# Later preparation of the sine weights and a new slot order in a fused attention and trigonometric layer

**Trace summary.** One profiled execution on the slowest core, in us unless ns is written; L12 is line 12 of the kernel. 1 busy time (PEld: TensorE's weight loads), 2 busy tenths in 40 slices (PEclk: granted clock), 3 DMA queues, 4 the chain that ended last, 5 costly groups with the idle time before them and its releaser, 6 DMA issues.

```text
span 2677.2 us, 47088 instructions; the slowest of 8 cores (2659.3 to 2677.2 us)
## 1 busy us (share of the span) xinstructions
PE 2554.7 (95%) x16752; PEld 1547.1 (58%) x16752; DVE 1399.7 (52%) x2796; ACT 973.8 (36%) x2189; POOL 534.2 (20%) x676
## 2 busy tenths in 40 slices
PE   7899999999999998999999999999999999999998
PEld 6556565657565756565656566666654444444443
DVE  5544444444454544444545454444546466766675
ACT  4433242424242424242433333333434234433333
POOL 0112121222222222212222222121213111111111
PEclk9999999999999998999999999999999999999999
DMA  7112121212121212112121212121261655555563
GB/s 255 64 32 65 33 64 32 64 35 61 40 56 40 56 40 77 51 56 64 33 64 33 71 27 70 41 67 44 64 189 41 211 142 123 132 138 140 150 150 75
DMA packets 261654, 213.50 MB, mean 80 GB/s; under 512 B 178224, under 2 KB 227632, under 8 KB 260400
## 3 DMA queue, kind: packets, MB, share of 16 engines
q1 hardware_dynamic: 261424, 210.49, 29.0%
HBM read 117.64 MB, written 50.33 MB: 63 GB/s over the span
## 4 chain that ended last, share of the span: by engine, by line
PE 83%; DMA 5%; DVE 4%; issue 3%; POOL 2%; ACT 2%; SPq 1%; DVEq 0%; ACTq 0%; POOLq 0%
PE pb L907 19%; PE pb L292 18%; PE pb L367 13%; PE pb L333 12%; PE pb L432 7%; PE pb L509 6%; PE pb L473 5%; PE pb L703 3%; DMA r_sb<-thb 2%; PE pb L567 2%; DMA x<-r_sb 1%; POOL r_sb L394 1%; DVE stats L449 1%; SPq L59 1%; DMA r_sb<-phb 1%
## 5 line engine op out<-in xcount | busy, mean ns | idle before, releaser
L292 PE MATMUL pb<-xth,wreg 128*128 128x256 bf16 x3840 | 713.8, 278 | 0.0
L461 POOL TENSOR_SCALAR p_sb<-p_sb,stats 128x384 f32<-128x384 f32 (+2 forms) x512 | 357.2, 709 | 1377.6 <-DVE stats L457 821.1
L452 ACT ACTIVATE p_sb<-pb,stats 128x384 f32<-128x384 f32 (+2 forms) x512 | 287.4, 562 | 835.9 <-DVE stats L449 805.4
L292 PE MATMUL pb<-xtl,wreg 128*128 128x256 bf16 x1920 | 533.2, 278 | 0.0
L292 PEld LDWEIGHTS pb<-xth,wreg 128*128 128x128 bf16 x3840 | 381.6, 99 | 120.6 <-issue 70.2
L447 DVE TENSOR_TENSOR pb<-pb,mask_s 128x256 f32<-128x256 f32 (+1 forms) x512 | 209.9, 410 | 294.9 <-PE pb L432 294.7
L367 PE MATMUL pb<-wreg,aoh 128*128 128x512 bf16 x1024 | 309.8, 379 | 0.0
L333 PE MATMUL pb<-wreg,xth 128*128 128x512 bf16 x1024 | 305.0, 379 | 4.0 <-ACT q_sb L311 2.6
L432 PE MATMUL pb<-k_sb,q_sb 64*128 64x384 f32 (+2 forms) x1408 | 233.9, 433 | 74.7 <-ACT p_sb L452 74.7
L449 DVE TENSOR_REDUCE stats<-pb 128x1 f32<-128x384 f32 (+2 forms) x512 | 272.8, 533 | 54.6 <-DVE pb L447 2.3
L482 DVE COPY pt_sb<-pb 128x384 f32<-128x384 f32 (+2 forms) x256 | 135.4, 529 | 197.2 <-PE pb L473 196.9
(11 more groups left out here) (109 smaller groups left out, 3141.6 us busy)
## 6 DMA issues: line engine op xcount, KB each, us to landing
x_sb<-x SPq DMA_DIRECT2D x64, 512.0 KB, 5.3
r_sb<-x SPq DMA_DIRECT2D x32, 512.0 KB, 6.0
x<-r_sb SPq DMA_DIRECT2D x32, 512.0 KB, 2.7
wreg<-x SPq DMA_DIRECT2D x32, 512.0 KB, 7.7
y<-wreg SPq DMA_DIRECT2D x64, 256.0 KB, 2.7
trig<-o_sb SPq DMA_DIRECT2D x64, 128.0 KB, 2.0
sums<-o_sb SPq DMA_DIRECT2D x32, 256.0 KB, 3.4
wreg<-trig SPq DMA_DIRECT2D x4, 2048.0 KB, 19.8
```

Of the source, the lines that this page charges most:

```text
L292: e.matmul(bank[b][:, 0:256], a, r, start=s, stop=z)
L452: texp = ac.inc(lambda e, e2=e2, pu=pu, sc=sc: e.activation(pu, sc, AF.Exp, bias=stats[:, col + e2:col + e2 + 1], scale=1.0, accum_out=sta ...
L461: tok["p", e2, qs] = po.inc(lambda e, e2=e2, pu=pu: e.tensor_scalar(pu, pu, stats[:, col + 4 + e2:col + 5 + e2], 1.0, op0=ALU.mult, op1=AL ...
```

**Starting point.**

| what | before |
|---|---|
| time, median of 3 executions (lowest to highest) | 2694.57 us (2693.46 to 3006.41) |
| the profiled execution's own time | 2678.75 us |
| its span, on the slowest core (core 1) | 2677.2 us |
| spans of the 8 cores | 2659.3 to 2677.2 us |
| PE busy | 2554.7 us, 95% |
| DVE, ACT, POOL busy | 1399.7, 973.8, 534.2 us |
| mean granted PE clock, core 1 | 0.980 of full speed |
| 90 to 250 us: PE busy, granted clock | 148.67 of 160 us, 0.97 |
| 250 to 1010 us: PE busy, granted clock | 729.95 of 760 us, 0.98 |
| 1010 to 1710 us: PE busy, granted clock | 666.51 of 700 us, 0.97 |
| 1710 to 1830 us: PE busy, granted clock | 115.42 of 120 us, 0.97 |
| 1830 us to the end: PE busy, granted clock | 824.11 of 847 us, 0.99 |

**Reference program.**

```python
# x: 16 sequences x 2048 x 1024, float32; 16 heads of 64; window 256
def attn(x, wq, wk, wv, wo):              # sliding window: blocks of 256 queries
    q, k, v = proj(wq), proj(wk), proj(wv)        # x @ w.T, split in blocks and heads
    k2 = concat(previous block of k, k); v2 = likewise
    s = einsum(q, k2) / 8                         # masked to the last 256 keys
    return (softmax(s) @ v2) @ wo.T
def ffn(x, theta, phi, theta_noise, phi_noise):
    real = x @ cos(theta + theta_noise)
    imag = x @ sin(phi + phi_noise)
    return sqrt(real * real + imag * imag)
x = x + layernorm(attn(layernorm(x), wq, wk, wv, wo))
x = x + layernorm(ffn(layernorm(x), theta, phi, theta_noise, phi_noise))
```

**Change tried.** The parts of a chunk are put on the list at the end of slot 2 and not of slot 1. In the two blocks with two chunks the list is emptied, and the residual's load and the next layernorm queued, after slot 6 and not after slot 5. Within each slot the second query tile's scores come after the fourth group of dense steps, right before `attend`, and not ahead of that group. In slot 6 the dense steps are shared out 1, 1, 1, 1, 3, which for seven steps were 1, 2, 1, 1, 2.

```diff
-        pend = []
+        pend, done = [], 5
...
                 if len(dense) == 4 and s in (2, 3, 4, 5, 6):
                     per = [1, 1, 1, 0, 1]
+                if s == 6 and not last:
+
+                    per = [1, 1, 1, 1, 3]
                 transposes(g, s, 0)
                 go(per[0])
...
                 go(per[2])
                 fill(1)
+                go(per[3])
                 nxt(1)
-                go(per[3])
                 fill(2)
...
-                if s == 1 and g > 0:
-                    for i in range((g - 1) * 16 // (NB - 2), min(g * 16 // (NB - 2), 16)):
+                if s == 2 and g > 0:
+                    chunks = range((g - 1) * 16 // (NB - 2), min(g * 16 // (NB - 2), 16))
+                    for i in chunks:
                         later += trig_chunk(i)
-                if s == 5:
+                    done = 5 if len(chunks) < 2 else 6
+                if s == done:
                     while later:
                         later.pop(0)()
                     load_res(g)
-                if s == (2 if last else 5) and NB > 1:
+                if s == (2 if last else done) and NB > 1:
                     later += ln_x()
```

**Forecast.** PE was taken to bound the attention, idle mostly in one wait for an exponential. 2695 - 60 - 40 - 15 = 2580 us, taken as 2585 for small new waits, range 2560 to 2640.

**After the run.** The kernel now needs 4.1% less time.

The kernel takes 2582.23 us (median of 4 executions, 2578.91 to 2612.18) against 2694.02 us for the kernel before: a ratio of 0.9587 with a 95% interval of 0.9565 to 0.9608.

What follows compares the result with a forecast made beforehand.

Steps and rivals of the forecast that it cites:

- 60 us of waiting: Attention: of PE's 74.7 us waiting for an exponential before the second query tile's scores, 60 us come back.
- 15 us of changes between number formats: Each of some 125 slots: scores directly before AV save one bf16/f32 change, about 0.1 us entering, perhaps as much leaving.
- VectorE's wait was to shrink to 0 to 3 us a chunk: DVE before a freshly loaded chunk's sum: moved about 5.6 us later, a 6 to 8 us wait shrinks to 0 to 3.
- The second price: PE behind the exponential wait: runs at the lower clock for a while, about 2.9 us lost, 40 us for 14 waits.
- The feared other side: Later scores' softmax: remaining load wait stops PE some 3 us per chunk, gives back about 80 us, near 2660; chance 0.11.

**Why the prediction was right, and where one step failed.**

The forecast was 2585 us, within 2560 to 2640, from 2695 less 60 us of waiting, 40 us of clock and 15 us of changes between number formats. The measured median is 2582.23 us.

**The main cause is the wait of VectorE for a chunk of theta or phi.** With the chunk's parts queued a slot later and nothing else changed the kernel took 2573 to 2574 us, and a core that took 2664.2 us before took 2570.3. With no part moved, but the chunk's loads left out, that core took 2578.3 us. The load can't start before the residual's store has freed its buffer; the sum that waits for it stood ahead of a softmax on VectorE, and TensorE's next scores waited for that softmax. Queued later, the sum finds its data there.

**The wait was there, and a little more than its size came back.** On core 1, the slowest core before, the profile showed 74.7 us of TensorE waiting for an exponential, and 60 were expected back. In the changed kernel 4.3 us of that wait are left on core 1; since other waits grew, its idle time went from 122.5 to 61.0 us, by 61.5. With the chunk moved alone the idle time went to 51.8, by 70.7: the 60 were 10 short for the move itself, and the new order took 9 back. VectorE's wait was to shrink to 0 to 3 us a chunk: on the core that is slowest after, it is 31.0 us in 16 waits, 1.9 us each, at most 3.9. As expected it now falls behind the first scores' softmax, where AV and the dense steps cover it.

**The second price, the clock, was right, and a little too high.** About 2.9 us were expected to be lost at the lower clock after each wait, 40 us in all. With the chunk moved alone the busy time of the same matmuls in the same order fell from 2554.7 to 2519.7 us on core 1, by 35.0, and from 2554.5 to 2520.2 on core 5, by 34.3, where the granted clock rose from 0.982 to 0.997. The 2.9 us were read behind the longest of the waits, 7.20 us. One trace shows it directly: 7 us behind a wait of 7.20 us were granted 0.55, the 13 us ahead of it 1.00. The Trainium skill, "TensorE: Matmul & The Clock Gate", section "HAM oscillation — how this bites in real kernels", says that waits of TensorE for data, where they are long enough, put the clock back to half, so that the work behind each of them starts slow; the trace agrees, with 0.55 behind that gap.

**The 15 us for the new order were wrong.** The step was that scores directly before AV save one change between bf16 and f32 in each of some 125 slots, with nothing to pay (AV is the product of the softmax with v). The sum itself was loose: 0.1 us for entering and as much for leaving make 25 us in 125 slots, and 15 were taken. The saving is there: between the first tile's scores of one slot and of the next, a slot of six projection steps takes 12.54 us after (1343.48 to 1356.02 us on core 5) and 12.65 us in the kernel with the chunk moved alone (1347.44 to 1360.09), 0.11 us less, or 14 us in 125 slots. Over that core, busy time falls by 8.4 us (2520.2 to 2511.8). But idle time rises by 8.8 us (50.1 to 58.9), and the span is 2570.7 us against 2570.3. Lines of TensorE's part of the chain that ended last, first with the chunk moved alone and then after:

```profile
1350.36 1.31 PE pb L292 x12
1351.67 0.86 PE pb L432 x8
1352.53 1.42 PE pb L292 x12
1353.95 1.45 PE pb L509 x16
```

```profile
1346.40 2.62 PE pb L292 x24
1349.02 0.86 PE pb L432 x8
1349.88 1.45 PE pb L509 x16
```

The 0.11 us are the second group of twelve, 1.42 us behind scores and 1.31 in one run with the first. What pays for it: dense steps that stood between the scores and AV, and covered a late copy of a transposed tile, are done before the scores, and the parts for VectorE and ScalarE come earlier with them. AV waits for VectorE's copy 15.2 us in place of 11.0 on that core, and the steps of the v projection wait 3.4 us in place of 0.8 for the eviction of q. With the parts put back behind the scores, undisturbed cores took 2569.5 us against 2573.6, so about 4 us of it are the parts. Over all executions the chunk moved alone was, if anything, faster than the whole change: undisturbed cores took 2568.6 us in the mean (24) against 2573.9 (28), though on different chips. With the old place of the chunk the new order did harm: that core took 2695.9 us against 2664.2, since a wait of AV for ScalarE's copy (38.8 us in 14) came behind the scores' wait.

**How near the sum was is partly luck.** The two profiled executions differ by 97 us (2678.75 to 2581.59 us), the medians by 112. The terms for the wait and the clock, 60 + 40, fit the first; the 115 of the forecast fit the second. They were read from an execution of 2678.75 us and taken from a median of 2694.57, 16 us higher, and the 15 us that did not come for the new order made up for that. The feared other side, a residual wait that keeps 80 us of the cost, did not come: AV's waits, 2.0 us at most on the slowest core, left the granted clock of all cores at 0.995 to 0.997.

**What to carry to other kernels.**

An engine that waits in program order for a load holds up whatever is queued behind it. Look for such a load by what released the engine that feeds the bottleneck, and move the load's consumer behind work that the bottleneck needs sooner; where the load itself can't start earlier, the consumer's place is what is left. Price a wait of TensorE by its idle time and by the busy time of the stretch behind it at either clock: here the second was more than half of the first (34 us beside 60 on core 5, with the chunk moved alone). Matmuls that stand between a producer and its consumer hide the other engines' latency, so bunching them to save 0.11 us a slot has to be paid for from that cover.

**What the runs showed of the hardware that was not expected.**

Many short waits of TensorE cost no clock. With VectorE's sum put one step later, seven waits of AV of 1.12 to 1.69 us and one of 2.17 us on core 5 left the granted clock at 1.00 in the 7 to 8 us behind each. One of 2.18 us was followed by 8 us at 0.79, and one of 2.66 us by 7.3 us at 0.77. In the kernel before, a wait of 3.02 us on that core was followed by 7.6 us at 0.78, but one of 2.96 us, 109 us from the start, by 8.7 us at 1.00: the length of the wait alone did not decide. The mean clock of all cores was 0.992 to 0.995 with the sum one step later, though the idle time was still 75.1 us on core 5, and 0.980 to 0.984 in the kernel before.

Two waits close together went with as low a clock as one longer wait. With the new order alone, a wait of 3.23 us was followed by the scores' matmuls and another wait of 3.03 us, and the mean clock of the undisturbed cores was 0.975 to 0.978, below the kernel before. Behind such a pair 7 us were granted 0.61; in the kernel before, on the same core, 7 us behind single waits of 4.48 and 4.84 us were granted 0.56 and 0.64. Whether it took both waits is not shown: the single one of 3.02 us above was followed by a fall too, to 0.78. By stretch on core 5 (us, busy PE, PEld, DVE, ACT and POOL with their counts; granted clock, DMA share, GB/s), the first wait still lies at 1.00, and the work behind the second at 0.61:

```profile
1017.00:1021.00 4.00, 0.77 (x7) 0.47 (x6) 3.02 (x5) 0.82 (x3) 0.00 (x0) 1.00 0.00 1
1021.00:1024.00 3.00, 0.58 (x4) 0.00 (x0) 0.66 (x2) 2.97 (x5) 1.15 (x2) 0.78 0.01 3
1024.00:1031.00 7.00, 6.39 (x40) 4.67 (x41) 4.26 (x9) 4.52 (x10) 0.00 (x0) 0.61 0.26 75
```

In the same kernel the sine starts 1.30 us after the start of its table load (1021.54 to 1022.84 us on core 5), and the load takes 1.28 us. The Trainium skill, "ScalarE: Activation LUTs", section "What ACT_TABLE_LOAD costs", gives 1283 ns for the load, which agrees, and as much again (about 1380 ns) for a drain; between these two instructions no such time shows.
